# Attention steps placed by a table per engine, a first block cast on chip, later expert loads and another order at the end

## What was changed

- Each attention step has a position per engine in a table (PE, DVE, ACT, POOL), relative to its unit; each engine sorts its own steps by it.
- The first block of 512 rows and the first key weight are loaded as float32 by the sync engine's queue, and cast to bfloat16 by VectorE and ScalarE, half each. GpSimd issues its other first loads once the block has landed.
- GpSimd loads the first expert's four first-layer matrices at row tiles 10 to 13 in place of 2, 5, 8 and 11.
- Expert 6 too gathers its rows from the table, adds on chip and stores them without the adding transfer.
- At the end eight of the sixteen row tiles are stored by the sync engine's queue, ScalarE normalises the first four tiles within the last expert's first layer, and GpSimd has another order of scales and stores.

```diff
...
+ADDED = 6
+PLAIN = 8
...
+PLACE = {
+    ('G',): (-2, -0.159, -0.173, -0.185, None),
+    ('GT',): (-2, -0.057, -0.025, None, None),
+    ('P', 0): (-2, 0.029, 0.021, None, None),
+    ('P', 1): (-2, 0.036, 0.022, None, None),
+    ('C', 0): (-2, 0.234, None, 0.193, None),
+    ('C', 1): (-2, 0.316, None, 0.270, None),
+    ('P', 2): (-2, 0.351, 0.344, None, None),
+    ('P', 3): (-2, 0.457, 0.476, None, None),
+    ('C', 2): (-2, 0.508, None, 0.508, None),
+    ('C', 3): (-2, 0.530, None, 0.532, None),
+    ('P', 4): (-2, 0.705, 0.637, None, None),
+    ('P', 5): (-2, 0.778, 0.778, None, None),
+    ('V', 0): (-2, 0.843, None, 0.843, None),
+    ('V', 1): (-2, 0.890, None, 0.869, None),
+    ('sq',): (-2, None, None, 0.987, None),
+    ('ss',): (-1, 0.060, 0.051, None, 0.079),
+    ('d1',): (-1, None, None, None, 0.095),
+    ('kt',): (-1, 0.121, None, 0.059, None),
+    ('t', 0): (-1, 0.164, 0.124, 0.170, 0.170),
+    ('gb',): (-1, 0.283, None, 0.201, None),
+    ('t', 1): (-1, 0.308, 0.232, 0.293, 0.225),
+    ('mt', 0): (-1, None, 0.329, None, None),
+    ('t', 2): (-1, 0.334, 0.357, 0.296, 0.279),
+    ('t', 3): (-1, 0.396, 0.393, 0.321, 0.343),
+    ('mt', 1): (-1, None, 0.459, None, None),
+    ('t', 4): (-1, 0.469, 0.483, 0.450, 0.455),
+    ('mt', 2): (-1, None, 0.608, None, None),
+    ('t', 5): (-1, 0.669, 0.591, 0.592, 0.649),
+    ('mt', 3): (-1, None, 0.821, None, None),
+    ('t', 6): (-1, 0.773, 0.742, 0.626, 0.700),
+    ('t', 7): (-1, 0.794, 0.813, 0.782, 0.883),
+    ('mt', 4): (-1, None, 1.003, None, None),
+    ('t', 8): (-1, 0.965, 0.889, 1.055, 0.986),
+    ('k', 0): (0, 0.086, 0.075, None, None),
+    ('u', 0): (0, 0.136, 0.117, None, None),
+    ('em', 0): (0, 0.144, None, 0.078, None),
+    ('o', 0): (0, 0.190, 0.266, 0.089, None),
+    ('k', 1): (0, 0.261, 0.226, None, None),
+    ('u', 1): (0, 0.333, 0.310, 0.300, None),
+    ('em', 1): (0, 0.352, None, 0.302, None),
+    ('o', 1): (0, 0.384, 0.513, 0.321, None),
+    ('em', 2): (0, 0.431, None, 0.434, None),
+    ('k', 2): (0, 0.438, 0.474, None, None),
+    ('u', 2): (0, 0.622, 0.588, 0.660, None),
+    ('o', 2): (0, 0.728, 0.768, 0.613, None),
+    ('k', 3): (0, 0.777, 0.680, None, None),
+    ('em', 3): (0, 0.782, None, 0.696, 0.741),
+    ('u', 3): (0, 0.813, 0.813, 0.819, None),
+    ('o', 3): (0, 0.938, 0.902, 1.033, None),
+    ('rms',): (1, None, None, -0.070, 0.061),
+    ('ot', 0): (1, 0.176, None, 0.089, None),
+    ('ot', 1): (1, 0.222, None, 0.181, None),
+}
+ENGINES = {"PE": 1, "DVE": 2, "ACT": 3, "POOL": 4}
...
+def lo_slot(t):
+
+    return NU - 2 + t // 4
+
+
+def order(engine):
+
+
+    steps = []
+    for n in range(NU):
+        for (kind, *i), place in PLACE.items():
+            if place[ENGINES[engine]] is not None and (n < 4 or kind not in ("G", "GT")):
+                steps.append((n + place[0] + place[ENGINES[engine]], (kind, n, *i)))
+    for t in (0, 4, 8):
+        steps += w_steps(t, t + 4)
+    steps += w_steps(12, NT + 3)
+    for _, x in sorted(steps, key=lambda p: p[0]):
+        yield x
...
+def wait_block(g, T, b):
+
+    if b == 0:
+        T.wait_ge(g.v_st.sem, g.v_st.at("hs"))
+        T.wait_ge(g.a_st.sem, g.a_st.at("hs"))
+    else:
+        T.wait_ge(g.d_hs[b].sem, g.d_hs[b].at())
+
+
+def dve_cast(g, V):
+
+    V.wait_ge(g.d_h0.sem, g.d_h0.at())
+    V.tensor_copy(out=g.hs_fm[0][:, 0:2048], in_=g.st_hs[:, 0:2048]).then_inc(g.v_st.sem, g.v_st.up("hs"))
+    V.wait_ge(g.d_k0.sem, g.d_k0.at())
+    V.tensor_copy(out=g.wt[1][:, 0:1024], in_=g.st_wk[:, 0:1024]).then_inc(g.v_st.sem, g.v_st.up("wk"))
+
+
+def act_cast(g, A):
+
+    A.wait_ge(g.d_hs[0].sem, g.d_hs[0].at())
+    A.activation(out=g.hs_fm[0][:, 2048:4096], in_=g.st_hs[:, 2048:4096],
+                 func=AF.Copy).then_inc(g.a_st.sem, g.a_st.up("hs"))
+    A.wait_ge(g.d_k0.sem, g.d_k0.at())
+    A.activation(out=g.wt[1][:, 1024:2048], in_=g.st_wk[:, 1024:2048],
+                 func=AF.Copy).then_inc(g.a_st.sem, g.a_st.up("wk"))
...
@@ pe_P @@
+        if (h, i) == (0, 0):
+            T.wait_ge(g.v_st.sem, g.v_st.at("wk"))
+            T.wait_ge(g.a_st.sem, g.a_st.at("wk"))
+        else:
+            T.wait_ge(d.sem, d.at(h))
     if h == 0:
-        T.wait_ge(g.d_hs[b].sem, g.d_hs[b].at())
+        wait_block(g, T, b)
@@ dve_moe @@
+            if e >= ADDED:
+                if tm == 0:
+                    V.wait_ge(g.d_gy.sem, g.d_gy.at(e, 3))
+                for nh in range(2):
+                    dve_add(g, V, e, tm, nh)
+                continue
...
+def dve_add(g, V, e, tm, nh):
+    y = g.ysc[tm][:, 512 * nh:512 * (nh + 1)]
+    V.scalar_tensor_tensor(out=y, in0=g.PS[(24 * e + 16 + 2 * tm + nh) % 6][:, 0:512],
+                           scalar=g.gcol[:, 4 * e + tm:4 * e + tm + 1], in1=y, op0=ALU.mult,
+                           op1=ALU.add).then_inc(g.v_f2.sem, g.v_f2.up(e, 2 * tm + nh))
@@ act_moe @@
+            if e == E - 1 and m in (9, 11, 13, 15):
+                act_fin(g, A, m // 2 - 4)
@@ pool_early @@
-    if t == 0:
+    if t == 10:
         P.wait_ge(g.pe_V.sem, g.pe_V.at(NU - 1, 1))
         for i in range(2):
             P.wait_ge(g.d_bs[i].sem, g.d_bs[i].at(NPC - 2 + i))
-    if t % 3 == 2 and t < 12:
-        load_w1(g, P, t // 3)
+    if 10 <= t < 14:
+        load_w1(g, P, t - 10)
@@ pool_moe @@
-            P.indirect_dma_start(out=g.accd[:, :],
-                                 out_offset=IndirectOffsetOnAxis(g.idxc[:, 4 * e + tm:4 * e + tm + 1], 0),
-                                 in_=g.ysc[tm], in_offset=None,
-                                 compute_op=ALU.add).then_inc(g.d_sc[tm].sem, g.d_sc[tm].up(e))
+            put = dict(out=g.accd[:, :], out_offset=IndirectOffsetOnAxis(g.idxc[:, 4 * e + tm:4 * e + tm + 1], 0),
+                       in_=g.ysc[tm], in_offset=None)
+            if e < ADDED:
+                P.indirect_dma_start(compute_op=ALU.add, **put).then_inc(g.d_sc[tm].sem, g.d_sc[tm].up(e))
+            else:
+                P.indirect_dma_start(**put).then_inc(g.d_sc[tm].sem, g.d_sc[tm].up(e))
         if e + 2 < E:
             pool_gather(g, P, e + 2)
-        if e == E - 2:
-            for j in range(4):
-                P.wait_ge(g.d_sc[j].sem, g.d_sc[j].at(e))
-            P.wait_ge(g.pe_f1.sem, g.pe_f1.at(E - 1, 7))
-            for j in range(4):
-                P.indirect_dma_start(out=g.ysc[j], out_offset=None, in_=g.accd[:, :],
-                                     in_offset=IndirectOffsetOnAxis(g.idxc[:, 4 * e + 4 + j:4 * e + 5 + j], 0)
-                                     ).then_inc(g.d_gy.sem, g.d_gy.up(j))
+        if ADDED <= e + 1 < E - 1:
+            pool_rows(g, P, e + 1)
+
+
+def pool_rows(g, P, e):
+
+    for j in range(4):
+        P.wait_ge(g.d_sc[j].sem, g.d_sc[j].at(e - 1))
+    if e == E - 1:
+        P.wait_ge(g.pe_f1.sem, g.pe_f1.at(e, 11))
+    for j in range(4):
+        P.indirect_dma_start(out=g.ysc[j], out_offset=None, in_=g.accd[:, :],
+                             in_offset=IndirectOffsetOnAxis(g.idxc[:, 4 * e + j:4 * e + j + 1], 0)
+                             ).then_inc(g.d_gy.sem, g.d_gy.up(e, j))
@@ sp_final @@
-        d = g.d_fl[t]
+        d = g.d_fl[t // 2]
         Y.dma_start(out=g.fin[t], in_=g.accd[128 * t:128 * (t + 1), :]).then_inc(d.sem, d.up(t))
+    for t in range(PLAIN):
+        Y.wait_ge(g.a_fin.sem, g.a_fin.at(t))
+        Y.dma_start(out=g.out[128 * t:128 * (t + 1), :], in_=g.fin[t]).then_inc(g.d_out.sem, g.d_out.up(t))
+    Y.wait_ge(g.d_out.sem, g.d_out.at(PLAIN - 1))
@@ pool_last @@
-    pool_scale(g, P, NT + tm, NT + tm + 1)
     P.wait_ge(g.a_fin.sem, g.a_fin.at(NT + tm))
+    if tm == 0:
+        P.wait_ge(g.d_out.sem, g.d_out.at(PLAIN - 1))
@@ pool_final @@
     pool_scale(g, P, 0, 4)
-    for t in range(0, NT, 4):
-        if t + 4 < NT:
-            pool_scale(g, P, t + 4, t + 8)
-        for i in range(t, t + 4):
-            pool_put(g, P, i)
-    for tm in range(4):
-        pool_last(g, P, tm)
-    P.wait_ge(g.d_out.sem, g.d_out.at(NT - 1))
+    pool_rows(g, P, E - 1)
+    for t in (4, 8, 12):
+        pool_scale(g, P, t, t + 4)
+    for t in range(PLAIN, NT):
+        if t == 12:
+            pool_scale(g, P, NT, NT + 1)
+        pool_put(g, P, t)
+    pool_scale(g, P, NT + 1, NT + 2)
+    pool_scale(g, P, NT + 2, NT + 3)
+    pool_last(g, P, 0)
+    pool_last(g, P, 1)
+    pool_scale(g, P, NT + 3, NT + 4)
+    pool_last(g, P, 2)
+    pool_last(g, P, 3)
+    P.wait_ge(g.d_op.sem, g.d_op.at(NT - 1))
     P.wait_ge(g.d_fo.sem, g.d_fo.at(3))
 
 
+def act_fin(g, A, t):
+
+    x = g.fin[t] if t < NT else g.ysc[t - NT]
+    A.wait_ge(g.p_ln.sem, g.p_ln.at("out", t // 4 * 4 + 3 if t < NT else t))
+    A.activation(out=x, in_=x, func=AF.Identity, scale=g.fnc[:, 80 + t:81 + t],
+                 bias=g.fnc[:, 100 + t:101 + t]).then_inc(g.a_fin.sem, g.a_fin.up(t))
+
...
@@ pool_weights, pool_program @@
-    for k in (1, 0, 2):
+    for k in (1, 0, 2) if h > 0 else (0, 2):
...
-    pool_hs(g, P, 0)
```

(74 more changed lines are left out.)

## The computation

```python
def _delta_rule_chunkwise(q, k, v, beta, c=CHUNK):
    ...
    def step(S, inp):
        q_i, k_i, u_i, w_i = inp
        a = jnp.where(incl_lower, jnp.einsum('bhik,bhjk->bhij', q_i, k_i), 0.0)
        u_new = u_i - w_i @ S
        o_i = q_i @ S + a @ u_new
        S = S + jnp.einsum('bhck,bhcv->bhkv', k_i, u_new)
        return (S, o_i)
...
q = _causal_dwconv_silu(hs @ Wq.T, wq_conv)      # k and v likewise
o = (1.0 - mix) * o_d + mix * ema_out
o = o * jax.lax.rsqrt(jnp.mean(o * o, -1, keepdims=True) + EPS_RMS) * onorm_w
return o.reshape(b, l, h * dv) @ Wo.T
...
probs = jax.nn.softmax(jnp.einsum('bsd,ed->bse', x, choice_w), axis=-1)
G, I = jax.lax.top_k(jnp.swapaxes(probs, -1, -2), k)
h = jax.nn.silu(jnp.einsum('bekd,edf->bekf', x_in, w1))
x_mlp = jnp.einsum('bekf,efd->bekd', h, w2)
out = jnp.zeros_like(x).at[b_idx, I].add(G[..., None] * x_mlp)
...
x = _layernorm(x + attention(x))
x = _layernorm(x + experts(x))
```

## The kernel as it stood

| what | value |
|---|---|
| median time | 1288.43 us |
| profiled execution: its own time, its span | 1290.57 us, 1289.0 us |
| spans of the eight cores | 1275.8 to 1289.0 us |
| TensorE (PE) busy | 1068.4 us, 83% |
| VectorE (DVE), ScalarE (ACT) busy | 528.6 us, 531.9 us |
| GpSimd (POOL) busy | 335.3 us |
| chain that ended last: PE, issue, DVE, ACT, DMA, POOL | 66%, 9%, 8%, 6%, 6%, 4% |

### One profiled run, no edit

One profiled execution on the slowest core, in us unless ns is written; L12 is line 12 of the kernel. 1 busy time (PEld: TensorE's weight loads), 2 busy tenths in 40 slices (PEclk: granted clock), 3 DMA queues, 4 the chain that ended last, 5 costly groups with the idle time before them and its releaser, 6 DMA issues.

```text
span 1289.0 us, 23531 instructions; the slowest of 8 cores (1275.8 to 1289.0 us)
## 1 busy us (share of the span) xinstructions
PE 1068.4 (83%) x7559; PEld 580.0 (45%) x7559; DVE 528.6 (41%) x1200; ACT 531.9 (41%) x965; POOL 335.3 (26%) x499
## 2 busy tenths in 40 slices
PE   2888898788887888888778139999999999999990
PEld 0355555455554555554444124444444444444430
DVE  3255655555555555555646552212120212101281
ACT  0356655555555555555657212121212222121351
POOL 3112222522233222222221112222131313121244
PEclk9989999999999999998989559999999999999985
DMA  9955795844485554413569983999999999997883
GB/s 145 126 131 125 150 178 115 144 120 112 104 164 131 132 131 101 113 51 122 141 185 267 207 159 61 155 236 156 222 174 208 181 199 201 183 201 116 226 314 143
DMA packets 105876, 203.97 MB, mean 158 GB/s; under 512 B 8224, under 2 KB 57376, under 8 KB 105760
## 3 DMA queue, kind: packets, MB, share of 16 engines
q0 software_dynamic: 73264, 113.54, 54.2%
q1 hardware_dynamic: 32496, 88.93, 21.0%
HBM read 217.41 MB, written 67.11 MB: 221 GB/s over the span
## 4 chain that ended last, share of the span: by engine, by line
PE 66%; issue 9%; DVE 8%; ACT 6%; DMA 6%; POOL 4%; SPq 0%; DVEq 0%; ACTq 0%; POOLq 0%
PE ps L1299 15%; PE ps L1320 15%; PE ps L435 11%; PE ps L482 4%; PE ps L968 3%; PE ps L698 2%; DMA AR<-accd 2%; DMA AR<-hsT 2%; PE ps L879 1%; PE ps L519 1%; ACT AR L504 1%; DMA AR<-hs 1%; PE ps L700 1%; PE ps L710 1%; DVE AR L1167 1%
## 5 line engine op out<-in xcount | busy, mean ns | idle before, releaser
L1299 PE MATMUL ps<-AR 128*128 128x512 bf16 x1024 | 234.9, 381 | 11.0 <-ACT AR L1381 11.0
L1320 PE MATMUL ps<-AR 128*128 128x512 bf16 x992 | 220.8, 381 | 0.0
L435 PE MATMUL ps<-AR 128*128 128x512 bf16 x768 | 192.7, 396 | 8.6 <-ACT AR L806 3.4
L1320 PEld LDWEIGHTS ps<-AR 128*128 128x128 bf16 x992 | 96.1, 98 | 112.2 <-issue 6.2
L1397 ACT ACTIVATE AR<-ps 128x512 bf16<-128x512 f32 x128 | 76.5, 597 | 166.7 <-PE ps L1299 166.7
L1299 PEld LDWEIGHTS ps<-AR 128*128 128x128 bf16 x1024 | 92.9, 97 | 112.1 <-issue 17.1
L1381 ACT ACTIVATE AR<-ps 128x1024 bf16<-128x1024 bf16 x32 | 32.8, 1024 | 230.3 <-PE ps L1247 230.3
L1351 DVE TENSOR_SCALAR AR<-ps,gcol 128x512 f32<-128x512 f32 x56 | 39.5, 746 | 198.2 <-PE ps L1320 198.2
L471 DVE CAST AR<-ps 128x512 bf16<-128x512 f32 x96 | 66.6, 694 | 124.8 <-PE ps L435 124.4
L435 PEld LDWEIGHTS ps<-AR 128*128 128x128 bf16 x768 | 73.7, 100 | 91.6 <-issue 24.7
L753 ACT ACTIVATE AR<-ps 128x512 bf16<-128x512 f32 x160 | 86.5, 595 | 22.4 <-PE ps L700 22.4
(11 more groups left out here) (176 smaller groups left out, 1666.7 us busy)
## 6 DMA issues: line engine op xcount, KB each, us to landing
AR<-w POOLq DMA_DIRECT2D x36, 1024.0 KB, 22.3
AR<-w POOLq DMA_DIRECT2D x56, 512.0 KB, 7.4
w<-AR SPq DMA_DIRECT2D x56, 512.0 KB, 3.7
AR<-w SPq DMA_DIRECT2D x28, 1024.0 KB, 17.0
AR<-hs SPq DMA_DIRECT2D x16, 512.0 KB, 6.6
accd<-AR SPq DMA_DIRECT2D x16, 512.0 KB, 5.7
AR<-accd SPq DMA_DIRECT2D x16, 512.0 KB, 20.8
AR<-hsT POOLq DMA_DIRECT2D x4, 1024.0 KB, 35.9
```

Of the source, the lines that this page charges most:

```text
L435: mm = T.matmul(ps[:, 0:512], w[:, kk, 128 * (i % 2):128 * (i % 2 + 1)], g.hs_fm[b][:, 512 * kk:512 * (kk + 1)], start=(kk == 0), stop=(kk ...
L1299: mm = T.matmul(ps[:, 0:512], w1[:, kk, 128 * (m % 4):128 * (m % 4 + 1)], xe[:, KTOP * kk:KTOP * (kk + 1)], start=(kk == 0), stop=(kk == 7))
L1320: mm = T.matmul(pss[nh][:, 0:512], g.h_fm[kk][:, 128 * tm:128 * (tm + 1)], w2[:, kk % 4, 512 * nh:512 * (nh + 1)], start=(kk == 0), stop=( ...
```

## Expected

The prediction took attention to be bound by TensorE waiting inside its own order of work, and the end by GpSimd's chain. It summed 1288.4 - 30 - 8 - 13 + 3 = 1240 us, range 1215 to 1266.

## On the chip

The kernel now needs 6.3% less time.

The kernel took 1208.59 us (median of 4 runs, 1207.21 to 1209.13) against 1288.95 us before: a ratio of 0.9373, 95% interval 0.9357 to 0.939, or 80.4 us less. The profiled executions have spans of 1207.5 us and 1289.0 us on their slowest cores.

What follows compares the result with a forecast made beforehand.

Steps and rivals of the forecast that it cites:

- Attention: In attention, other work placed between dependent steps covers most of the 33.0 us wait for u's copy: 30 us off.
- strongest way to a slower kernel: In attention, private orders block engines on late steps, 2.5 us in each of 16 units: 1317 us; slower 0.06.
- Start: At the start, another queue and two casts ready the first block near 14 us, not 23.4: 8 us off.
- End: At the end, fewer GpSimd puts, regrouped scalings and an earlier ScalarE shorten GpSimd's chain: 13 us off.
- Crowding: Four weight loads fall together where a residual load already held the chain 11.63 us: 3 us added.

## Looking back

### Why the prediction was right in direction and too small

The forecast was 1240 us, from 1215 to 1266: 30 us less in attention, 8 less at the start, 13 less at the end, 3 more from weight loads that now crowd together. The kernel took 1208.6 us.

The main cause of the measured outcome is the table of positions: put alone into the kernel before, it took 1212.9 and 1215.2 us in two runs against 1289, 75 of the 80 us. It works by the order in which each engine, which serves its steps strictly one after another, meets them. Going from one list to the table step by step, the runs split the 75 us:

- 45 us come from a new common order. With one list for all engines, made from the table's TensorE column, and the step rms (the scaling of a finished unit's output, by ScalarE and GpSimd) directly after its unit, the kernel took 1243.8 us.
- 11 us come from one more pair on ScalarE: with its squares for the next unit also ahead of the last t step, that list took 1232.9 us.
- 19 us, down to 1214 with every engine's own positions, were not traced to single steps.

The same list with rms behind the next unit's sums took 1282.2 us. The old list had rms ahead of them, so the 38 us between 1282.2 and 1243.8 are the price of such a meeting and no part of the gain over the kernel before.

**Attention, forecast 30 us, 75 with the table alone.** The mechanism was right: other work now stands between the copy of u and the state step, and that wait, 33.0 us before, is gone. The size was wrong, and this is the step that failed. The term was sized from that one wait, cut down for hops that would still end late, while the windows it was read from showed 82 us of gaps; TensorE's busy time was taken as fixed; and the engines' own positions were given no gain, where they brought 30 us over a common list. With the change TensorE's gaps over that work fell from 78.8 to 32.2 us, 47 us, and its busy time for the same matmuls from 459.2 to 435.8 us, 23 us. Much of the second part is the clock: its granted mean rose from 0.96 to 0.99 over that work. The two traces' records of the granted clock hold 38.6 us at the half level before, with TensorE busy in 37.0 of them, and 6.7 and 6.5 us after. If matmuls take twice as long there, half of that busy time is lost, so up to 15 us is an estimate of what the clock gave back. The rest of the busy time was not taken apart.

**That each engine's own order matters** was in the forecast only as its strongest way to a slower kernel: an engine blocked on a step that comes late in each unit, at 2.5 us in each of 16 units, 40 us. That mechanism is real and its price was near: in the single list with rms too late, GpSimd served the next unit's sums first, TensorE waited 44.5 us in 15 waits for it, and 38 us of time came back when rms was moved. The table does not have that meeting.

**Start, forecast 8 us, measured next to none.** The block was to be ready near 14 us. Its first half was there at 9.0 us, but the second half only at 15.0, and ScalarE had cast it at 18.2 us; the gate weights' load then held the first matmul until 19.8 us, 3.6 us earlier than before. These 3.6 us were lost again. Before, VectorE did its twelve diagonal products, 7.3 us, from 5.9 us on, inside the wait for the block; after, they stand behind the cast of the key weight and run from 21.8 to 29.0 us, ahead of its first copies, for which TensorE waits 4.2 us. The first V step came at 48.8 us, with the table alone and the old start at 49.2. The forecast moved the load and did not ask what else stood in VectorE's program between it and the first use. Issuing the constants earlier changed nothing (1208.7 us), since the key weight's load and not the constants held that program; doing the products ahead of the casts was not tried.

**End, forecast 13 us, measured about 14, in part by luck.** This is read from the traces, from the last expert's first matmul to the end, 93.4 us before and 79.5 after; no run has the new end alone. The forecast's mechanism held: GpSimd, with fewer stores, still ends the chain, and its serial part there fell from 54.0 to 32.7 us, more than forecast. But it begins 7.4 us later after that matmul than it did, behind row loads that take 24.7 us in the chain in place of 20.6, which the forecast did not have. Its reason for stopping at 13, that the last matmuls end no earlier, did not decide: in neither kernel does the chain run through them.

**Crowding, forecast 3 us against, measured 8.** The forecast charged the four weight loads to the residual load alone. They cost mostly later: the gather of the first expert's rows takes 16.2 us in the chain where undoing this part leaves 3.8 us, and the kernel with these loads at their old places took 1200.7 us.

With the measured sizes the sum is 1289 - 75 - 0 - 14 + 8 = 1208 us. The direction was right with a chance of 0.91. The range ended at 1215, 6 us too high, by the attention term; the misses at the start and in the crowding, 13 us the other way, hid part of it.

### What to carry to other kernels

Read the worth of a better order from all gaps of the bound engine and from its granted clock in that stretch, not from the longest line of its waits: here one wait showed 33 us, all gaps 79 us, and the new order gave 75. When several engines walk one list, look at each engine's timeline at the seam between two rounds for a step that waits, or runs, while a ready one stands behind it; two such pairs, on engines that are busy under two thirds of the time, cost 38 and 11 us in a list that was otherwise the same. And when a load is made earlier, look up what the same engine does between its landing and the first use, and what other transfers the freed place in the queue now meets.

### What the runs showed of the hardware that was not expected

Short gaps cost TensorE beyond their own length: around a gap in which it was busy 3.5 of 6 us, the granted clock's mean was 0.61, and in the next 6 us, busy throughout, 0.82; the same pair of 128x256 matmuls took 0.38 us ahead of it (at 331.8 us) and 0.63 us behind it (at 341.9 us). Over attention the mean is 0.93 in the single list with the late rms (62 to 600 us, 464.6 us busy), 0.96 before (459.2 us) and 0.99 with the table (434.9 us), for nearly the same matmuls. Before, no gap in that work was longer than 2.2 us, and 38.6 of its 538 us were still at the half level.

Two small constant loads issued ahead of the first block on the same queue moved the landing of its first half by 2.9 us (cast at 11.88 in place of 9.01 us on the slowest cores; 9.7 to 12.0 in place of 7.2 to 10.0 us over all eight).
